# Slot tables and filler tails computed at the end of the mixing stage, and first-slot waits moved

**Profiler page.** One profiled execution on the slowest core, in us unless ns is written; L12 is line 12 of the kernel. 1 busy time (PEld: TensorE's weight loads), 2 busy tenths in 40 slices (PEclk: granted clock), 3 DMA queues, 4 the chain that ended last, 5 costly groups with the idle time before them and its releaser, 6 DMA issues. The chain is left out here.

```text
span 1308.6 us, 26932 instructions
## 1 busy us (share of the span) xinstructions
PE 1154.8 (88%) x9544; PEld 583.9 (45%) x9544; DVE 964.0 (74%) x1588; ACT 886.7 (68%) x1773; POOL 543.6 (42%) x887
## 2 busy tenths in 40 slices
PE   7969588899999999999999999996991499999995
PEld 4535222332333333333333332321870399999994
DVE  5645698898899999999989999930692266666663
ACT  4655146688788888888888888885660366666662
POOL 3000034455555746656666410200384134444443
PEclk9989588899899999999999999998995699999998
DMA  9996601151141241342421400001994212212210
GB/s 315 308 238 185 139 5 37 38 103 58 55 93 53 70 91 38 86 80 70 87 75 38 75 6 6 10 10 38 279 331 175 65 57 65 72 57 65 64 50 1
DMA packets 97763, 120.54 MB, mean 92 GB/s; under 512 B 30869, under 2 KB 81305, under 8 KB 96414
## 3 DMA queue, kind: packets, MB, share of 16 engines
q1 hardware_dynamic: 91682, 106.20, 30.4%
q0 software_dynamic: 5952, 12.62, 2.9%
HBM read 84.19 MB, written 37.99 MB: 93 GB/s over the span
## 5 line engine op out<-in xcount | busy, mean ns | idle before, releaser
L1154 DVE TENSOR_REDUCE part<-ps_s 128x2 f32<-128x1024 f32 (+2 forms) x576 | 636.5, 1158 | 62.6 <-PE ps_s L1019 41.8
L1116 ACT ACTIVATE pr<-ps_w 128x512 f32<-128x512 f32 (+2 forms) x1152 | 579.0, 578 | 136.6 <-PE ps_w L1044 129.7
L1044 PE MATMUL ps_w<-qh,kh 53*128 53x512 f16 (+3 forms) x1280 | 333.1, 357 | 21.3 <-DMA qh<-mrow 12.6
L1064 PE MATMUL ps_o<-pr,vall 128*32 128x512 f32 (+3 forms) x2560 | 306.4, 552 | 0.3
L1019 PE MATMUL ps_s<-kh,qh 51*128 51x512 f16 (+3 forms) x1280 | 268.9, 363 | 30.6 <-DVE part L1154 21.9
L1044 PEld LDWEIGHTS ps_w<-qh,kh 53*128 53x128 f16 x1280 | 96.8, 95 | 276.7 <-ACT pr L1116 222.9
L1199 POOL TENSOR_SCALAR_AFFINE_SELECT pr<-pr 128x512 f32<-128x512 f32 x128 | 80.3, 638 | 198.7 <-ACT pr L1116 197.9
L1237 POOL TENSOR_SCALAR wst<-wst,ffn 128x256 f32<-128x256 f32 x128 | 118.4, 925 | 100.3 <-ACT pr L1116 98.8
L1846 ACT ACTIVATE ge<-ps,b1c,ffn 128x256 f32<-128x256 f32 x184 | 92.6, 553 | 88.3 <-PE ps L1795 88.3
L1868 DVE SCALAR_TENSOR_TENSOR gp<-ge,ffn,gp 128x512 f16<-128x512 f32 x92 | 70.5, 766 | 98.1 <-ACT gp L1849 98.1
L1795 PE MATMUL ps<-hp,w1p 128*128 128x256 f16 x1104 | 127.9, 277 | 7.1 <-DVE hp L1861 3.7
(11 more groups left out here) (212 smaller groups left out, 1116.0 us busy)
## 6 DMA issues: line engine op xcount, KB each, us to landing
w1p<-in_w_dram SPq DMA_DIRECT2D x8, 1024.0 KB, 7.9
w1p<-in_w SPq DMA_DIRECT2D x8, 1024.0 KB, 10.1
qk_rows<-parts SPq DMA_DIRECT2D x64, 128.0 KB, 2.9
wst<-in_w_dram SPq DMA_DIRECT2D x16, 512.0 KB, 4.4
wst<-in_w SPq DMA_DIRECT2D x16, 512.0 KB, 3.4
w_rows<-parts SPq DMA_DIRECT2D x16, 512.0 KB, 3.3
w2p<-w_rows SPq DMA_DIRECT2D x8, 1024.0 KB
qh<-qk_rows SPq DMA_DIRECT2D x48, 128.0 KB
```

What stands on the lines that cost most here:

```text
L1044: mm = nc.tensor.matmul(ps_w[:, bank, n * w:(n + 1) * w], kh[r % 2][row:row + R_ALL, j % 2, kb * P:(kb + 1) * P], qh[r % 2][row:row + R_AL ...
L1064: mm = nc.tensor.matmul(ps_o[HW * j:HW * (j + 1), col:CH], vall[:, b * (S // P) + kb, at:at + HW], pr[:, (r * NS + s) % NPR, j, col:CH], s ...
L1116: nc.scalar.activation(pr[:, gs % NPR, j:j + h, col:CH], ps_w[:, n % NW, 0:h * w].rearrange("p (h q) -> p h q", h=h), ACT.Exp, scale=exp_s ...
L1154: nc.vector.tensor_reduce(into, ps_s[:, at % 2, :, 0:h * n].rearrange("p b (h k) -> p b h k", h=h), AX.X, ALU.max).then_inc(s_read, 1)
```

**Old kernel.**

| | before |
|---|---|
| median of 3 | 1309.88 us (1306.58 to 1313.77) |
| profiled execution, time | 1310.71 us |
| profiled execution, span | 1308.6 us |
| TensorE busy | 1154.8 us, 88% of the span |
| VectorE busy | 964.0 us, 74% |
| ScalarE busy | 886.7 us, 68% |
| GpSimd busy | 543.6 us, 42% |
| DMA, slices from 949, 981 and 1014 us | 331, 175 and 65 GB/s |

**Task.**

```python
h = _layernorm(x) * (1 + ca) + sa
x = x + ga * _L0_attn_ref(h, L0_attn_W_qkv, L0_attn_W_o)
h = _layernorm(x) * (1 + cb) + sb
# _L0_ffn_ref(h, ...):
logits = einsum('bsd,de->bse', h, Wg) + bg
expert_idx = argmax(logits, axis=-1)
g = gelu(einsum('bsd,edh->bseh', h, W1) + b1)
y = einsum('bseh,ehd->bsed', g, W2) + b2
x = x + gb * take_along_axis(y, expert_idx, axis=2)
```

**Modification.**

`stage_route` is gone as a stage. Its VectorE chain becomes `place_slots()` at the end of the mixing stage's VectorE program, behind a wait for the last update of the ends. The eight filler transfers are started by the mixing stage's SyncE program as soon as `tails` is set, ahead of the last two loads of `w2p`, which no longer wait for the scatters; the stage's end waits for the fillers' landing. The larger tables lie in `at`, whose tiles have been read by then. In the expert stage TensorE waits for `b2_set` in `down(0)` instead of ahead of `up(0)`; ScalarE runs one gelu on a 128x1 tile first; VectorE does `turned_in(0)` ahead of `mody`.

```diff
@@ stage_mix, sync
-                sp.wait_ge(scattered, 16 * NT)
+                sp.wait_ge(tails_set, 1)
+                for e in range(E):
+                    r = sp.value_load(tails[0:1, e:e + 1], min_val=e * REGION, max_val=e * REGION + NTOK)
+                    sp.dma_start(g.sorted_h[bass.ds(r, TS), :].rearrange("(n p) d -> p n d", p=P),
+                                 g.filler[:].unsqueeze(1).to_broadcast([P, NB, ROW])).then_inc(tails_out, 16)
                 for e in range(W2_IN_MIX, E):
                     load_weights(e)
                 for i in range(NX):
                     sp.wait_ge(x1_out[i], 16 * len(range(i, NCH, NX)))
+                sp.wait_ge(tails_out, 16 * E)
@@ stage_mix, vector
+                def place_slots():
...
+                    nc.vector.tensor_copy(tails[:], g.ends[:]).then_inc(tails_set, 1)
...
                     route(u, 3)
+                v.wait_ge(placed, NCH * PLACED)
+                place_slots()
@@ stage_route
-def stage_route(nc, g):
...
@@ stage_experts, tensor
                     e = pe.value_load(g.expert[0:1, i:i + 1], min_val=0, max_val=E - 1)
+                    if i == 0:
+                        pe.wait_ge(b2_set, 1)
...
                 pe.wait_ge(ones_set, 2)
-                pe.wait_ge(b2_set, 1)
                 pe.wait_ge(g.w2_in, 16 * E)
@@ stage_experts, scalar
+                nc.scalar.activation(warm[:], g.filler[:, 0:1], ACT.Gelu)
                 high_in(0)
@@ stage_experts, vector
+                turned_in(0)
                 nc.vector.tensor_scalar(mody[:], g.mod[:, :, 3, :], scale_of(S_OUT), None, ALU.mult).then_inc(mody_set, 1)
-                turned_in(0)
@@ build
             if 3 in stages: stage_mix(nc, g)
-            if 4 in stages: stage_route(nc, g)
```

More of the change, by code:

```diff
@@ L1297, in stage_mix @@
         x1_v = g.x1_rows.rearrange("(n t p) d -> n p t d", p=P, t=TPC)
+        NS2 = SLOTS + 2
+        amount = sb("amount", [P, E])
+        over = at[:, 1].rearrange("p t d -> p (t d)")[:, 0:E * NT].rearrange("p (e n) -> p e n", e=E)
+        tiles = sb("tiles", [P, E])
+        cum = sb("cum", [P, 2, E])
+        first = sb("first", [P, E])
+        shift = sb("shift4", [P, E])
+        past, come, inside, row = (at[:, 0].rearrange("p t d -> p (t d)")[:, i * NS2 * E:(i + 1) * NS2 * E]
+                                   .rearrange("p (n e) -> p n e", e=E) for i in range(4))
+        exp_f, some, row_f = (sb(n, [P, NS2]) for n in ("exp_f", "some", "row_f"))
+        tails = sb("tails", [P, E], i32)
+        dve, tails_set, tails_out = sem("dve4"), sem("tails_set"), sem("tails_out")
+        region = g.const[:, C_REGION:C_REGION + E]
+        tile = g.const[:, C_TILE:C_END]
         MIX, NORM, SCALED, TURN, GATE, SCATTER = 1, 2, 3, 6, 7, 4 * TPC
@@ L1466, in route, with link @@
                         put(n - 1, k - 7)
+                def place_slots():
+                    def link(ins):
+                        link.n += 1
+                        ins.then_inc(dve, 1)
+                        v.wait_ge(dve, link.n)
+                    link.n = 0
+                    nc.vector.tensor_copy(tails[:], g.ends[:]).then_inc(tails_set, 1)
+                    link(nc.vector.tensor_tensor(amount[:], g.ends[:], region, ALU.subtract))
+                    link(nc.vector.tensor_tensor(over, amount[:].unsqueeze(2).to_broadcast([P, E, NT]),
+                                                 g.const[:, C_THR:C_THR + NT].unsqueeze(1).to_broadcast([P, E, NT]),
+                                                 ALU.is_gt))
+                    link(nc.vector.tensor_reduce(tiles[:], over, AX.X, ALU.add))
+                    link(nc.vector.tensor_copy(cum[:, 0, :], tiles[:]))
+                    j, d = 0, 1
+                    while d < E:
+                        nc.vector.tensor_copy(cum[:, 1 - j, 0:d], cum[:, j, 0:d])
+                        link(nc.vector.tensor_tensor(cum[:, 1 - j, d:E], cum[:, j, d:E], cum[:, j, 0:E - d], ALU.add))
+                        j, d = 1 - j, 2 * d
+                    link(nc.vector.tensor_tensor(first[:], cum[:, j, :], tiles[:], ALU.subtract))
+                    link(nc.vector.scalar_tensor_tensor(shift[:], first[:], -float(TS), region, ALU.mult, ALU.add))
+                    tile_b = tile.unsqueeze(2).to_broadcast([P, NS2, E])
+                    nc.vector.tensor_tensor(past, cum[:, j, :].unsqueeze(1).to_broadcast([P, NS2, E]), tile_b, ALU.is_le)
+                    link(nc.vector.tensor_tensor(come, first[:].unsqueeze(1).to_broadcast([P, NS2, E]), tile_b,
+                                                 ALU.is_le))
+                    link(nc.vector.tensor_reduce(exp_f[:], past, AX.X, ALU.add))
+                    nc.vector.tensor_scalar(g.expert[:], exp_f[:], float(E - 1), None, ALU.min)
+                    link(nc.vector.tensor_tensor(inside, come, past, ALU.subtract))
+                    link(nc.vector.tensor_tensor(row, inside, shift[:].unsqueeze(1).to_broadcast([P, NS2, E]),
+                                                 ALU.mult))
+                    nc.vector.tensor_reduce(some[:], inside, AX.X, ALU.add)
+                    link(nc.vector.tensor_reduce(row_f[:], row, AX.X, ALU.add))
+                    link(nc.vector.tensor_scalar(exp_f[:], tile, float(TS), -float(FILL), ALU.mult, ALU.add))
+                    link(nc.vector.tensor_tensor(some[:], some[:], exp_f[:], ALU.mult))
+                    link(nc.vector.tensor_tensor(some[:], some[:], row_f[:], ALU.add))
+                    nc.vector.tensor_scalar(g.start[:], some[:], float(FILL), None, ALU.add)
@@ L1674, in stage_experts @@
         b1c = sb("b1c", [P, 2, FC])
+        warm = sb("warm", [P, 1])
         number = sb("number", [P, 2, NB])
```

**Forecast.** Where the change acts, a chain of hand-overs, no engine, was taken to bound the kernel. 15.2 + 1.8 - 1.0 = 16.0 us gave 1294 us, 8 times in 10 between 1289 and 1300.

**After the run.** Faster: a run takes 0.76% less time than it did.

| | before | after |
|---|---|---|
| median | 1308.9 us, 4 runs (1306.58 to 1313.77) | 1299.01 us, 4 runs (1297.62 to 1300.23) |
| ratio to before | | 0.9924, 95% interval 0.9899 to 0.9949 |
| profiled execution: time, span | 1310.71, 1308.6 us | 1300.23, 1298.5 us |
| ends of the regions final | 989.23 us | 989.40 us |
| first instruction of the expert stage's chain | 1021.81 us | 1013.26 us |

The kernel became 0.8% faster, about 10 us; 16 were forecast. The table places all of it: up to the final ends and from the first matmul of `up(0)` on the two profiles agree within 0.2 us, and between them lie 40.91 us before and 30.66 us after.

The account below looks back on a forecast made before the run.

Parts of the forecast that it names:

- the first slot: At up(0), which starts 1.79 us behind its operand: without the wait for b2s ahead of it, about 1.8 us go.
- where the time was, and that it would stay: Last 14.4 us before the experts hold only tables and fillers; VectorE, idle 18.26 us, fits the tables; TensorE keeps the shift.
- The gelu table and `mody`: In the expert stage's first slot: not on the chain that bounds the kernel, so changing them brings nothing.
- the step that failed: End of mixing stage: scatters, landed at 1004.4 us, still end it; experts start at about 1006.7, 15.2 us earlier.
- the stage end: Between mixing and expert stages: one stage end costs 2.3 us, by the step from 1005.18 to 1007.50.
- The rival: Fillers, w2p and scatters saturate the DMA; stage end some 18 us later than thought, leaving 1312 us; no chance of its own.
- the 1 us set against: Around the mixing stage's end: 1 us deducted for fillers and w2p loads holding up scatters or the first ht load.

**Why the prediction was right in direction and 5 us short.**

**Main cause of the gain.** The kernel went from 1308.9 to 1299.0 us, 10 us less where 16 were forecast; that lies inside the stated range of 1289 to 1300, near its end. By the two profiles the whole gain lies between the final counts and the first matmul of the first slot: 40.91 us before, 30.66 after. The run with the whole change except that the last two w2p loads still waited for the scatters splits it. There the experts started 19.8 us behind the final counts instead of 32.6: 12.8 us came from doing tables and fillers beside the scatters, with one stage less. Letting the w2p loads go without that wait gave 4.1 us of it back (23.9). The first slot brought 1.5 us: from the experts' start to `up(0)` 8.33 us became 6.80. The sum, 12.8 - 4.1 + 1.5 = 10.2 us, is what the profiles differ by. The times do not confirm the 4.1 us: the run with the wait kept took 1299.58 us, because 1.2 us were lost again in the first slot and the other 2.9 are smaller than the spread between runs (1292.77 to 1302.57).

**Right in part: where the time was, and that it would stay.** VectorE had room for the tables, as forecast: they were done 6.3 us behind the final counts, ahead of the last scatter's issue. TensorE carried the shift to the end: from `up(0)` on the kernel took 278.4 us as against 278.5. But it was not so that nothing but tables and fillers ran in the last 14.4 us ahead of the experts: the two w2p loads moved until about 1011 us, at a share of 0.92 of the DMA engines and 349 GB/s, and the fillers, issued from 1008.71, moved behind them. The fillers landed about 12.9 us behind their first issue there, and 11.3 in the run that issued them with nothing beside them.

**Right, a little oversized: the first slot.** 1.8 us were forecast for taking the wait for the scaled biases (b2s) away from `up(0)`. The gap between the operand and `up(0)` fell from 1.79 to 0.13 us. The gelu table and `mody` were said to bring nothing: in the kernel before the table load had ended at 1028.85, 4 us ahead of the first gelu at 1032.91, and TensorE waited for neither.

**Wrong, the step that failed: the scatters, landed at 1004.4 us as before, end the stage, so the experts start 15.2 us earlier, less 1 us for fillers and w2p loads that hold something up.** The scatters did end the stage, but they landed late: with a wait added that shows it, 21.2 us behind the final counts instead of 15.1. The experts started 8.55 us earlier, not 15.2. The prediction took the low DMA share beside the scatters, 0.29, as room for all that was added, and did not say what share the fillers and the w2p loads take. Its 234 GB/s for the fillers was the pace of their issues (239 with all 2.1 MB, 8 x 256 rows of 1028 bytes, where it took 2.06). An estimate from the share that each kind showed in a stretch of its own tells the room: the scatters need 0.29 of 15.1 us, which is 4.4 us of all 16 engines, the fillers 0.62 of 10 us, which is 6.2, and the w2p loads 0.92 of 6 us, which is 5.5. That is 16.1 us of work for the 15.1 us up to the forecast landing; without the w2p loads it is 10.6. Room by this sum does not mean no delay: without the w2p loads beside them the scatters still landed 1.6 us late. In the kernel after, the share is 1.12, 1.00 and 1.02 in the three stretches of 5 us from 995 to 1010 us; it adds up packet times, which can overlap.

**Which transfers did it.** Putting the wait for the scatters back ahead of the two w2p loads alone brought their landing from 21.2 to 16.7 us behind the counts: the w2p loads were 4.5 of the 6.1 us, the fillers 1.6. The Trainium skill, page "DMA: Bandwidth & Descriptors", section "Issuing engines are not separate DMA queues", says that transfers started by different engines run on the same 16 DMA engines and interleave; the trace agrees, with scatters issued at the same time as before (1001.68 and 1001.56 us) and landed 6.1 us later. That the transfers held each other up at the engines, and not in the memory behind them, is argued from the shares and not shown apart.

**A smaller miss: the stage end.** 2.3 us were taken, read from SyncE's last issue. Counted from the last scatter's landing it was 3.1 us before (1004.33 to 1007.4, SyncE's issues lying inside it) and 2.8 after. The late landing, 6.1 us, and this half microsecond make up the 6.6 us that the experts' start came short of the forecast.

**The rival.** That fillers, w2p and scatters together would fill the DMA engines was named as the way to the other side, with a price of some 18 us, and set aside for the low share. The filling is what happened; the price was 6 us. The 18 us priced the transfers as if they came on top of the old time; most of them moved in the time in which the share had been 0.3 before: the last packets of the scatters moved ahead of 1010 us and nearly all of w2p ahead of 1012. That the time still fell inside the range owes something to luck: the 1 us set against stood for a delay of 6.

**What to carry to other kernels.**

Before transfers are moved beside others, add up the time that each kind needs of all DMA engines, from a window in which it moves with nothing beside or queued ahead of it, and hold the sum against the stretch that is to take them; a low share of what is there now says little without the share of what is added. Transfers that are not needed until later should not be issued, without a wait, beside the last ones that end a stage: here they cost those 4.5 us. Issued 12 us or more ahead they cost the last scatter nothing, and behind it they lengthened the next stage's first loads by 1.2 us. When a stage's end is to be moved, ask for each engine what its program's last wait is for, and let the trace show that event with a wait of its own where it shows none.

**What the runs showed of the hardware.**

- A stage end is not one price. Between the event that ends a stage and the next stage's start lay 0.2 us where SyncE's wait for fillers came last, 1.3 us where SyncE's wait for the scatters came last, and 2.8 us where GpSimd waited for its own scatters too.
- The share of the DMA engines that the same transfers take is not fixed. The eight filler transfers (2.1 MB in rows of 1028 bytes) showed a share of 0.62 at 211 GB/s with nothing beside them, and 0.96 at 256 GB/s where they had queued behind the w2p loads, 1.08 at 339 GB/s in the first 2 us of that. Why their packets took longer there stays open.
- `mody`, the same VectorE instruction on 128x512 f32, took 2.10 us in the kernel before, where it started with GpSimd's memset of 1.81 us beside it (the row below), and 0.48 us after, where GpSimd was idle. The Trainium skill, page "SBUF — State Buffer", section "SBUF: two separate sides", says that VectorE, in some of its modes, and GpSimd share one pair of ports, which whichever starts first holds to the end of its instruction while the other waits. The longer duration fits a wait of that kind, but the records do not settle it: `mody` stands 0.02 us ahead of the memset and ends 0.27 us behind it, less than the 0.48 us that it takes alone, and which mode it ran in is not shown. It was not on the chain in either kernel.

```profile
1021.94 1.81 POOL L1757 MEMSET b2s<- 128x2048 bf16 x1 [19.41 <-POOLq L1610]
```
